# One product with a 0/1 matrix, in place of a transfer per tile, fetches the expert biases

## What was changed

The bias table `b1g` (128 partitions, 8 experts x 8 blocks) is transposed once by TensorE into `b1t` (64 x 128). For each tile list, VectorE makes `chosen`, 64 x (8 blocks x tiles), which is 1 where a row of the transposed table is the tile's expert and the block, and TensorE's product of the two gives all biases of the list, copied from PSUM to `bias` by ScalarE (first and second list) or VectorE (third list). The product that turns the list's column into a row now gives it on 64 partitions. The register load and the bias transfer of each tile leave SyncE's queue.

```diff
@@ -95,7 +95,8 @@
         gate_flat, act_flat = [arena[:, 2 * part + i * HB * SLOT:2 * part + (i + 1) * HB * SLOT] for i in range(2)]
         gate, act = [b.rearrange("p (j s) -> p j s", j=HB) for b in (gate_flat, act_flat)]
         b1g = sb("b1g", [P, NE, 2 * HB])
-        bias = sb("bias", [P, STEP, 2 * HB])
+        b1t = sb("b1t", [P, P])
+        bias = sb("bias", [P, 2 * HB, NTILE])
         b2p = sb("b2p", [P, NE * P], FP16)
         rwt = sb("rwt", [P, NE])
         rbb = sb("rbb", [P, NE])
@@ -133,13 +134,19 @@
         reached = sb("reached", [P, SEGS + 1])
         at_tile = sb("at_tile", [P, 1])
         tile_row = sb("tile_row", [P, 1])
-        entry = sb("entry", [P, 1])
-        entry_i = sb("entry_i", [1, NTILE], I32)
+        entry = sb("entry", [P, NTILE])
+        entry_i = sb("entry_i", [SEGS, NTILE], I32)
+        of_expert = sb("of_expert", [SEGS, NTILE])
+        of_block = sb("of_block", [SEGS, 2 * HB])
+        expert_at = sb("expert_at", [SEGS, 1])
+        row_i = sb("row_i", [P, 2], I32)
+        of_row = sb("of_row", [SEGS, 1])
+        chosen = sb("chosen", [SEGS, 2 * HB, NTILE])
         ones32 = sb("ones32", [P, SEGS])
         ones8 = sb("ones8", [P, NE])
         unused = sb("unused", [P, 4])
-        toff_i = sb("toff_i", [1, 2, NTILE], I32)
-        tex_i = sb("tex_i", [1, 2, NTILE], I32)
+        toff_i = sb("toff_i", [SEGS, 2, NTILE], I32)
+        tex_i = sb("tex_i", [SEGS, 2, NTILE], I32)
         pad_i = sb("pad_i", [P, 2, NE], I32)
         padrow = sb("padrow", [P, 2, ROWW])
 
@@ -294,7 +305,15 @@
 
         def list_row(n):
 
-            return t_ps[1][0:1, SEGS:SEGS + NTILE] if n == 2 else list_ps[0:1, 0:NTILE]
+            return t_ps[1][0:SEGS, SEGS:SEGS + NTILE] if n == 2 else list_ps[0:SEGS, 0:NTILE]
+
+        def bias_of(n):
+
+            lo, hi = list_of[n]
+            at = (t_ps[1] if n == 2 else list_ps)[:, P:P + 2 * HB * (hi - lo)]
+            return at.rearrange("p (j t) -> p j t", j=2 * HB)
+
+        list_of = [(0, NTILE), (0, KNOWN), (KNOWN, NTILE)]
 
         def wait(eng, semaphore, value):
 
@@ -370,11 +389,6 @@
                     sp.dma_start(meta[:, t % METAS, :, :],
                                  rows_dram[f][bass.ds(row0, SLOT), P:].rearrange("(r p) w -> p r w", p=P))\
                         .then_inc(s_meta[t % STEP], 16)
-                    expert = sp.value_load(tex_i[0:1, f, t:t + 1], min_val=0, max_val=NE - 1)
-
-                    wait(sp, s_act[HB - 1], n(1 - STEP))
-                    sp.dma_start(bias[:, t % STEP, :].unsqueeze(1), b1g[:, bass.ds(expert, 1), :])\
-                        .then_inc(s_bias[t % STEP], 16)
                     if f > 0 and t == KNOWN - NE:
 
                         sp.wait_ge(s_ends, 1)
@@ -384,7 +398,6 @@
                     if t == STEP:
                         pad_end()
 
-                sp.wait_ge(s_b1u, 1)
                 expert_tiles(f, load)
 
                 if f == 0:
@@ -568,13 +581,21 @@
                         weight_high(e)
                 exp_dif(0, g)
                 second_row(0, g)
+            act_e.wait_ge(s_b1t, 1)
+            nc.scalar.copy(b1t[0:SEGS, :], y_ps[0][0:SEGS, 0:P]).then_inc(s_b1c, 1)
             for e in range(NE - 3, NE):
                 weight_high(e)
+
+            def list_biases(n):
+
+                lo, hi = list_of[n]
+                act_e.wait_ge(s_btab, n + 1)
+                nc.scalar.copy(bias[:, :, lo:hi], bias_of(n)).then_inc(s_bias, 1)
 
             def gates(f, t, j, n):
                 act_e.wait_ge(s_up[j], n(1))
                 nc.scalar.activation(gate[:, j, :], up_bank(f, t, j)[:, 0:SLOT], ACT.Silu, scale=1.0 / WS,
-                                     bias=bias[:, t % STEP, j:j + 1]).then_inc(s_gate[j], 1)
+                                     bias=bias[:, j, t:t + 1]).then_inc(s_gate[j], 1)
 
             def act_high(t, half, n):
                 act_e.wait_ge(s_act[2 * half + 1], n(1))
@@ -597,7 +618,8 @@
 
             def tile(f, t, n, dma):
 
-                act_e.wait_ge(s_bias[t % STEP], dma(STEP, 16))
+                if f > 0 and t == KNOWN:
+                    act_e.wait_ge(s_bias, 3)
                 gates(f, t, 0, n)
                 if t >= 1:
                     act_high(t - 1, 1, lambda u: n(u - 1))
@@ -635,6 +657,8 @@
                         if g + 2 < BATCH:
                             transposed(number["lru", 0, g + 2])
                 table_for(ACT.Silu, 1 + 2 * f)
+                list_biases(f)
+                act_e.wait_ge(s_bias, f + 1)
                 if f > 0:
                     normalise(number["ffn", 1, LATE])
                 act_e.wait_ge(s_tab, f + 1)
@@ -698,12 +722,18 @@
             for h in range(HALVES):
                 V.scalar_tensor_tensor(place[:, h * NE:(h + 1) * NE], rev_f[:, NE:2 * NE], float(NE), rev_f[:, 0:NE],
                                        ALU.mult, ALU.subtract)
-            V.tensor_scalar(tile_row[:, :], rev_f[:, 2 * NE:], float(NE * SLOT), None, ALU.mult)
+            V.tensor_scalar(tile_row[:, :], rev_f[:, 2 * NE:], float(NE * SLOT), float(NE), ALU.mult, ALU.add)
+            V.tensor_scalar(row_i[:, 0:1], rev_i[:, 2 * NE:], NE.bit_length() - 1, None, ALU.logical_shift_right)
+            link(V.tensor_scalar(row_i[:, 1:2], rev_i[:, 2 * NE:], NE - 1, None, ALU.bitwise_and))
+            V.tensor_copy(expert_at[:, :], row_i[0:SEGS, 0:1])
+            V.tensor_copy(of_row[:, :], row_i[0:SEGS, 1:2])
+            V.tensor_scalar(of_block[:, :], rev_f[0:SEGS, 0:NE], -1.0, float(NE), ALU.mult, ALU.add)
             for k in range(TOPK):
                 for g in range(BATCH):
                     ins = V.tensor_copy(rows[:, k, g, :, P:P + 1].bitcast(I32),
                                         dest_i[:, k, g, :].unsqueeze(2))
             link(ins)
+            link(V.tensor_scalar(of_block[:, :], of_block[:, :], of_row[:, :], None, ALU.is_equal))
 
             def measure(n):
 
@@ -835,15 +865,23 @@
                                                          step_of[:, 0:ends], ALU.is_le, ALU.mult))
                 yield from linked(V.tensor_reduce(at_tile[:, :], reached[:, 0:ends], AX, ALU.add))
                 yield from linked(V.tensor_tensor(at_tile[:, :], at_tile[:, :], tile_row[:, :], ALU.add))
-                V.tensor_scalar(entry[:, :], at_tile[:, :], float(NE), float(NOWHERE), ALU.add, ALU.min)                    .then_inc(s_entry, 1)
-
-            def tile_list(n, f, lo, hi):
-
+                V.tensor_scalar(entry[:, :], ident[:, 0:NTILE], at_tile[:, :], float(NOWHERE), ALU.mult, ALU.min)\
+                    .then_inc(s_entry, 1)
+
+            def tile_list(n, f):
+
+                lo, hi = list_of[n]
                 dve.wait_ge(s_listed, n + 1)
                 yield from linked(V.tensor_copy(entry_i[:, lo:hi], list_row(n)[:, lo:hi]))
-                V.tensor_scalar(tex_i[:, f, lo:hi], entry_i[:, lo:hi], NE - 1, None, ALU.bitwise_and)
+                ins = V.tensor_scalar(tex_i[:, f, lo:hi], entry_i[:, lo:hi], NE - 1, None, ALU.bitwise_and)
                 V.tensor_scalar(toff_i[:, f, lo:hi], entry_i[:, lo:hi], NE.bit_length() - 1, None,
                                 ALU.logical_shift_right).then_inc(s_tab, 1)
+                yield from linked(ins)
+                yield from linked(V.tensor_scalar(of_expert[:, lo:hi], tex_i[:, f, lo:hi], expert_at[:, :], None,
+                                                  ALU.is_equal))
+                V.tensor_tensor(chosen[:, :, lo:hi], of_expert[:, lo:hi].unsqueeze(1).to_broadcast([SEGS, 2 * HB, hi - lo]),
+                                of_block[:, :].unsqueeze(2).to_broadcast([SEGS, 2 * HB, hi - lo]), ALU.mult)\
+                    .then_inc(s_chosen, 1)
 
             def weight_low(e):
                 for i, (hi, lo, a, b) in enumerate(((w1h, w1l, 0, 2 * HID), (w2h, w2l, 2 * HID, 2 * HID + HB * P))):
@@ -1048,14 +1086,14 @@
             row_parts(0, 2)
             together(choose(0, 2))
             weight_low(1)
+            dve.wait_ge(s_small, 16 * 10)
+            V.tensor_scalar(b1g[:, :, HB:2 * HB], b1g[:, :, HB:2 * HB], WS, None, ALU.mult).then_inc(s_b1u, 1)
             weights_and_slots(0, 2)
             row_parts(0, 3)
             together(choose(0, 3))
             together(tile_table(0, BATCH))
             weight_low(2)
-            together(tile_list(0, 0, 0, NTILE))
-            dve.wait_ge(s_small, 16 * 10)
-            V.tensor_scalar(b1g[:, :, HB:2 * HB], b1g[:, :, HB:2 * HB], WS, None, ALU.mult).then_inc(s_b1u, 1)
+            together(tile_list(0, 0))
             dve.wait_ge(s_b2, 3)
             link(V.tensor_tensor(b2b[:, 0, :], b2b[:, 1, :], b2h[:, 0, 0:NE * P], ALU.subtract))
             V.scalar_tensor_tensor(b2p[0:2, :], b2b[:, 0, :], ident[0:2, 1:2], b2h[:, 1, 0:NE * P],
@@ -1078,7 +1116,7 @@
                 yield from places
                 yield from tile_table(2, BATCH)
                 yield 99
-                yield from tile_list(2, 1, KNOWN, NTILE)
```

(40 more changed lines are left out.)

## What the kernel has to compute

```python
def _expert_ffn(xf, wa, ba, wb, bb):
    h = xf @ wa.T + ba
    h1, h2 = jnp.split(h, 2, axis=-1)
    h = jax.nn.silu(h1) * h2
    return h @ wb.T + bb

def ffn(x):                      # x (4, 1024, 128), 8 experts, top 2, hidden 512
    logits = x @ router_w.T + router_b
    topk_val, topk_idx = jax.lax.top_k(logits, 2)
    weights = jax.nn.softmax(topk_val, axis=-1)
    ...
    return (gathered * weights.reshape(-1, 2, 1)).sum(axis=1)

x = x + 0.5 * ffn(layernorm(x))
x = x + lru(layernorm(x))        # complex diagonal recurrence over 1024 steps, plus D * input
x = x + 0.5 * ffn(layernorm(x))
```

## Baseline

| what | value |
|---|---|
| time, median of 3 | 551.58 us (551.25 to 551.94) |
| span of the profiled execution (its own time is not listed apart) | 549.4 us |
| TensorE, VectorE, ScalarE, GpSimd busy | 82%, 78%, 65%, 55% |
| chain that ended last: TensorE, SyncE's queue, VectorE | 30%, 23%, 22% |
| first up product of the first pass | 67.2 us |
| bias transfers | 78, 4 KB each |

### Its profile

The page is one execution under the profiler, slowest core; times in us unless marked ns, Lnnn a source line. Parts: engine busy times, 40 slices in busy tenths (PEclk is TensorE's granted clock), DMA queues, the critical chain, the costliest instruction groups (busy, mean ns, idle before and its releaser), DMA issues.

```text
span 549.4 us, 15952 instructions
## 1 busy us (share of the span) xinstructions
PE 448.8 (82%) x4657; PEld 394.1 (72%) x4657; DVE 425.9 (78%) x1380; ACT 359.6 (65%) x805; POOL 301.2 (55%) x307
## 2 busy tenths in 40 slices
PE   7661189989999999985988985799988999999800
PEld 3551079879898988962788975598877999999800
DVE  8988778778798897627998998689975777777624
ACT  4897368768787787752307653688776888888700
POOL 1277877777777455550000577767677745545520
PEclk9555589999999999998797997799999999999955
DMA  8434645334434333206200111444344443232148
GB/s 262 148 108 113 163 100 100 100 95 91 84 76 80 66 56 56 59 6 229 78 0 1 36 51 53 89 85 83 89 105 105 90 68 69 52 67 59 29 156 302
DMA packets 94563, 50.27 MB, mean 91 GB/s; under 512 B 81902, under 2 KB 84720, under 8 KB 94484
## 3 DMA queue, kind: packets, MB, share of 16 engines
q1 hardware_dynamic: 85396, 32.31, 25.6%
q0 software_dynamic: 9088, 16.94, 11.2%
HBM read 17.25 MB, written 23.24 MB: 74 GB/s over the span
## 4 chain that ended last, share of the span: by engine, by line
PE 30%; SPq 23%; DVE 22%; issue 9%; DMA 8%; ACT 5%; POOL 1%; POOLq 0%; ACTq 0%; DVEq 0%
SPq L366 8%; PE bank L1308 5%; PE bank L1310 5%; PE bank L1309 5%; SPq L376 3%; SPq L370 3%; DMA yin<-y 3%; SPq L356 3%; DVE wst L1092 3%; SPq L373 3%; PE bank L1328 3%; PE bank L1329 3%; PE bank L1330 2%; DVE xres L977 2%; DMA xt_t<-rows 2%
## 5 line engine op out<-in xcount | busy, mean ns | idle before, releaser
L457 POOL DMA_INDIRECT y<-yout,meta x156 | 162.1, 1039 | 102.7 <-ACT yout L594 64.7
L439 POOL DMA_INDIRECT rows<-rows,slot_i x128 | 137.1, 1071 | 121.8 <-DVE slot_i L807 82.8
L1092 DVE SCALAR_TENSOR_TENSOR wst<-bank,bias,wst 128x256 f32<-128x256 f32 x312 | 148.5, 479 | 67.3 <-ACT wst L576 66.1
L1308 PE MATMUL bank<-xt_t,w1h 128*128 128x256 f16 x624 | 172.5, 276 | 30.2 <-DVE w2l L854 15.7
L576 ACT ACTIVATE wst<-bank,bias 128x256 f32<-128x256 f32 x312 | 145.5, 474 | 57.6 <-PE bank L1310 33.2
L1309 PE MATMUL bank<-xt_t,w1h 128*128 128x256 f16 x624 | 172.3, 276 | 0.0
L1310 PE MATMUL bank<-xt_t,w1l 128*128 128x256 f16 x624 | 172.2, 276 | 0.0
L1328 PE MATMUL bank<-w2h,wst 128*128 x624 | 122.3, 219 | 1.0 <-DVE wst L1098 0.8
L1330 PE MATMUL bank<-w2h,wst 128*128 x624 | 119.9, 219 | 0.0
L1329 PE MATMUL bank<-w2l,wst 128*128 x624 | 119.9, 219 | 0.0
L1098 DVE TENSOR_TENSOR wst<-wst 128x512 f16<-128x512 f32 x156 | 107.6, 690 | 5.6 <-ACT wst L584 5.4
(11 more groups left out here) (205 smaller groups left out, 512.1 us busy)
## 6 DMA issues: line engine op xcount, KB each, us to landing
yin<-y SPq DMA_DIRECT2D x16, 512.0 KB, 4.7
wst<-in_w_t SPq DMA_DIRECT2D x8, 512.0 KB, 5.3
y<-yout,meta POOLq DMA_INDIRECT x156
rows<-padrow SPq DMA_DIRECT2D x18, 130.0 KB
xres<-in_x SPq DMA_DIRECT2D x8, 256.0 KB, 5.1
wst<-in_w_t SPq DMA_DIRECT2D x8, 256.0 KB, 5.9
rows<-rows,slot_i POOLq DMA_INDIRECT x128, 2.5
out<-xres SPq DMA_DIRECT2D x4, 512.0 KB, 7.0
```

The lines of the kernel that those rows point to most:

```text
L439: pool.indirect_dma_start(out=rows_dram[f], out_offset=bass.IndirectOffsetOnAxis(ap=slot_i[:, k, f, g, t:t + 1], axis=0), in_=rows[:, k, g ...
L457: pool.indirect_dma_start(out=y_dram[f], out_offset=bass.IndirectOffsetOnAxis(ap=meta_i[:, t % METAS, r, 0:1], axis=0), in_=yout[:, t % OU ...
L1092: V.scalar_tensor_tensor(act[:, j, :], up_bank(f, t, j)[:, SLOT:], bias[:, t % STEP, HB + j:HB + j + 1], gate[:, j, :], ALU.add, ALU.mult) ...
L1308: T.matmul(o, w1h[:, bass.ds(at, P)], xt_t[:, t % STEP, 0, :], start=True, stop=False)
```

## Expected

SyncE's queue (5.1 us a tile with pads) and TensorE (4.07) were taken to bound the expert tiles by turns; 3.5 + 1 + 4 - 1 = 7.5 us off 551.6 gave 544 us, range 539.5 to 548.5.

## On the chip

The edit saved 2.3% of the run time.

The changed kernel takes 538.83 us (median of 4 runs, 538.71 to 540.06) beside 551.41 us for the kernel before in the same comparison: the ratio is 0.9768, with a 95% interval of 0.9742 to 0.9794. It is 12.6 us faster, where 7.5 us were forecast, and lies just under the range that was given. The span of the profiled execution is 537.1 us.

The account below looks back on a forecast made before the run.

Parts of the forecast that it names:

- four terms of the sum: Forecast gains of 3.5 us (first pass to tile 18), 1 (last tiles' biases), 4 (second pass), less 1 paid back.
- the first 18 tiles: First pass, until the queue hands over to TensorE: 79.9 us against 73.3 at TensorE's pace; 3.5 us taken as won.
- VectorE's leftover slots: First pass's first 18 tiles: with the low clock and GpSimd's crowded sends, said to keep some 3 us from the gain.
- GpSimd's crowded sends: First pass's first 18 tiles: with the low clock and VectorE's leftover slots, said to keep some 3 us from the gain.
- the rest of the first pass: After the handover to TensorE at 147.1 us: 1 us counted for the last tiles, from ScalarE's 15.8 us of bias waits.
- the second pass's tiles whose loads stand behind pads: Tiles 10 to 16 of the second pass, each 1.2 us too long before: 4 us forecast as won, after a cap.
- VectorE's late routing: Second pass, before tiles 10 to 16: said to cap the gain there, forecast at 4 us.
- what is paid back at the start: Before the first tile: wider list, two small products and copies cost about 1 us, later hidden under tile loads' landing.
- The other side's mechanism: Full GpSimd makes faster tiles wait on its sends; list work delays both passes about 1 us each; 553.5 us, slower 0.04.
- a late third product of biases: Part of the way to 553.5 us: TensorE waits for the third product at tile 12.

## Review

### Why the prediction fell short

**The main cause.** The time came from SyncE's queue. For each tile it worked through a register load and the issue of a bias transfer, 1.26 us, between one tile's loads and the next; with a pad in the same tile its pitch (from one tile's load to the next) was 5.3 us in the first pass, where TensorE needs 4.07 us a tile. Without the two the queue's own time is 3.7 us, and TensorE sets the pace. With the register load, the wait and the transfer put back into the queue, into a buffer that nobody reads, the kernel took 553.28 us beside 550.65 us for the kernel before: all of the gain went. Without the queue's wait for VectorE it was still 552.98 us. Three register loads a tile and no transfer gave 577.37 us. So it is the time of the queue's instructions; the late landing of the biases had at most some 1.7 us of the first pass, by the traces, and the wait for VectorE some 1.4 us, which is inside the noise.

The mechanism was right. What failed are the sizes: four terms of the sum, 3.5 + 1 + 4 - 1 us off, were measured as 6.1 + 2.6 + 5.8 - 2.6.

**Right: which engine, and which tiles.** The prediction said that the queue with pads was over TensorE's pace and without the biases would be under it. Tile 0 to 18 of the first pass and 9 to 18 of the second are where it had put most of the gain; tile 0 to 9 and 18 to 38 of the second pass didn't get faster (38.6 and 38.6 us; 81.1 and 81.4 us).

**Mis-sized: the first 18 tiles.** The prediction took the gap between the 79.9 us that 18 tiles took and the 73.3 us of TensorE's pace, and kept some 3 us of it back, for the low clock at the start, VectorE's leftover slots and GpSimd's crowded sends. Only 1.0 us stayed: 18 tiles took 74.3 us, and 6.1 us were won, not 3.5. TensorE's clock was low until 75.6 us, and yet only tiles 0 to 2 came further apart than the rest (4.7 and 4.5 us, then 4.1 and less). VectorE's slots and GpSimd's sends were still made, and no tile from the third on came later for them.

**Wrong: the rest of the first pass was taken for TensorE's own.** The prediction put down 1 us for tiles 18 to 38, out of ScalarE's waits for biases, and read the queue's chain as handing over to TensorE at 147.1 us. But these 20 tiles took 84.0 us, 4.2 us each, which was to be read in the same trace, and so were the queue and a bias transfer back in the chain of the kernel before (start us, us, what):

```profile
172.16 2.66 SPq L366
...
180.15 3.85 DMA bias<-b1g
...
198.05 2.04 SPq L366
```

They take 81.4 now, 2.6 us less. Here the queue had 3.8 us of work in a tile beside TensorE's 4.07, as long as no issue was slow. But a transposing load's issue, 1.2 us as a rule, took 2.66 us at 172 us and 2.04 us at 198 us, and 0.2 to 0.3 us of reserve a tile don't soon make that good. Seven of the 21 issues of tiles 18 to 38 took over 1.5 us in the first pass; in the second, with the same 3.8 us of work, it was two of 21, and there the stretch took 81.1 us. That the slow issues made the difference is argued from these counts; why they were slow is open. With the register load, the wait and the transfer put back, into the buffer that nobody reads, this stretch took 83.2 us, so 1.7 of the 2.6 us are the queue's. Late biases had the remaining 0.9 us at most.

**Mis-sized: the second pass.** 4 us were forecast for the second pass's tiles whose loads stand behind pads. It was 5.8 us: 37.6 us for tiles 9 to 18, 4.2 us a tile. VectorE's late routing, which was to cap the gain, capped it in tiles 9 to 12 alone (13.6 us before, 13.3 after). SyncE waits 10.6 us for the pads' places from VectorE, and it then catches up, at 3.7 us a load with a pad and 2.6 without, because it has reserve.

**Wrong in size: what is paid back at the start.** The wider list, the products and the copies were to cost 1 us before the first tile. The first tile came 2.6 us later. About half is put down to VectorE's new instructions. The other part, 1.3 us, is a wait that the list of new operations doesn't show: TensorE's transposition of the table stands ahead of the last batch's logits and waits for VectorE's scaling of the table, and VectorE then waits for those logits. With the transposition moved behind those logits the first tile came 0.7 us sooner, but the kernel's time was no better (539.07 us): the last weights and ScalarE's copy of the biases were next in line.

**The other side's mechanism didn't act.** The way to 553.5 us was a GpSimd so full that faster tiles only wait on its sends, and a late third product of biases. GpSimd was as full as feared in 68 to 143 us (58.4 us busy before, 58.2 us after), but no wait of ScalarE for its sends shows there. The third product of biases, at tile 12 of the second pass, took 0.50 us in the chain, and the tiles around it lost nothing that can be seen.

In sum: +2.6 - 6.1 - 2.6 - 0.2 - 5.8 + 0.3 comes to 11.7 us less (unrounded) at the first Silu of the last tile. Another 0.7 us behind it, which no term of the forecast had, makes the 12.3 us by which the spans differ.

### What to carry to other kernels

When a queue feeds a loop, put its pitch beside the pitch of the engine that it feeds, stretch by stretch. Over it, once the lead of the loads is used up, nearly each microsecond of queue work counts (50 of 56 us where a transfer of one partition slowed the queue in all tiles); a little under it, single slow issues can still put the loop behind, and the measured pitch of the loop (4.2 us beside 4.07) shows that better than the chain of waits, which in such a stretch names now one and now the other. One execution's trace isn't enough for a difference of 1 to 2 us: a spell of low clock, 3.4 us long, came with one tile 2.0 us late here. Many small per-tile transfers from a small table can be replaced by one product with a 0/1 matrix per list, if the new product isn't put ahead of older work on an engine that others wait for.

### What the runs showed of the hardware

- A transfer's bytes didn't set its price in the issuing queue. With 128 partitions of 32 bytes the issue took 0.52 us, with one partition of 32 bytes 0.78 us, and the register load right behind it 0.73 us and not 0.27 (medians); with 78 such transfers the kernel took 603.02 us and not 553.28. The hardware queue moved 85396 packets in the first case, 75412 in the second and 74164 with no transfer: 144 and 16 packets a transfer. The Trainium skill, "DMA: Bandwidth & Descriptors", section "Why a DMA increments its semaphore by 16 and not by 1", says that of the 16 counts a semaphore gets, each DMA engine in use posts one and the issuing sequencer writes the others itself, and that the number of engines follows the slowest dimension that isn't 1. By that rule, as an estimate, the 128 partitions go to 16 engines and the 8 numbers to 8, which leaves 8 counts to the sequencer; 128 + 16 and 8 + 8 packets agree with the trace. That these 8 counts are what made the issue longer is not shown by any run here.
- In the kernel before, a bias transfer's issue took 0.52 us in the queue (median), but in one place of the chain its data landed 3.85 us after the issue's start, from 180.15 to 184.0 us, before ScalarE could start. The Trainium skill, "Perfetto Trace Analysis", section "DMA Instruction — HWDGE (DVE, Sync)", says that the profiler's duration of such an instruction leaves out the movement of the data; the trace agrees. And yet it was mostly the queue time and not the landing that cost time here, as the landing ran beside other work and the issue did not.
- A register load with what comes with it (0.27 us for the load, 0.16 for the arithmetic, and the gaps) holds SyncE's queue for 0.55 us or more: three a tile cost 1.71 us up to the next instruction.
- A transposing load's issue held the queue for 1.23 us in the median in the kernel before, and for up to 2.66 us, with no wait shown for it.
